# From attention to layers on eight cores: spreading the last inverse by TensorE, a new order of the final small operations, and the first own graph in halves

## What was changed

1. At the end of attention the last graph's inverses are no longer turned, stored and loaded. TensorE multiplies each column of `rinv`, broadcast to 128x128, by the identity into `p_e`; ScalarE copies `p_e` to `rinv_all`; VectorE's last two normalizations read `p_u` in PSUM, where before ScalarE took it to SBUF first.
2. The final small operations are put in another order: those on the sums come ahead of the wait for the squares, and `shift3_up` is computed beside `shift3`. One more link stands in the chain up to the power.
3. The first own graph's elu, transposes, residual, statistics and high part run in two halves. ScalarE writes the high part `hh` itself, in f16, and the f32 `z` after it. Its aggregation goes through both 128-row outputs for the first half of the tiles, then the second graph's transposes, then the second half, the diagonal terms and the low part. The second graph's elu and statistics move ahead, and ScalarE does its LayerNorm Relus ahead of the copy of the first aggregation.

```diff
@@ attend_block, TensorE
+                if b == B - 1:
+                    e.wait_ge(y_done, TILES)
+                    for k in range(T):
+                        mm = e.matmul(p_e[:, k * P:(k + 1) * P], rinv[:, k:k + 1].to_broadcast([P, P]), ident[:], start=True, stop=True)
+                    mm.then_inc(last_spread, 1)
+                    return
@@ attend_block, ScalarE
             def take(b, o):
-                if not here(b):
+                if b == B - 1 and o == 0:
+                    e.wait_ge(last_spread, 1)
+                    e.wait_ge(norm_done, KD * b)
+                    e.activation(rinv_all[:], p_e[:], ACT.Copy).then_inc(last_taken, 1)
+                if not 0 <= b < B - 1:
                     return
@@ attend_block, VectorE
+                if b == B - 1:
+                    e.wait_ge(last_taken, 1)
+                    e.wait_ge(square_done, (B - 3) * KD)
+                    e.wait_ge(*((u_first, B) if o == 0 else (pv_done, TILES)))
+                    e.tensor_tensor_reduce(u_of(b)[:, o, :], p_u[:, o, :], rinv_all[:], 1.0, 0.0, ALU.mult, ALU.add,
+                                           sum3[:, o, b - 1:b]).then_inc(norm_done, 1)
                     return
...
             e.wait_ge(norm_done, B * KD)
-            e.wait_ge(square_done, (B - 1) * KD)
...
             link(e.tensor_reduce(off, sum3[:], AX, ALU.add))
+            link(e.tensor_scalar(off, off, total, None, ALU.mult))
+            link(e.scalar_tensor_tensor(off, centre, -(B - 1.0) / B, off, ALU.mult, ALU.add))
+            link(e.tensor_tensor(ve3, off, off, ALU.mult))
+            link(e.scalar_tensor_tensor(ve3, variance, 1.0 / B, ve3, ALU.mult, ALU.subtract))
+            link(e.tensor_scalar(ve3, ve3, EPS, None, ALU.add))
+            link(e.tensor_tensor(mean, centre, off, ALU.add))
+            link(e.tensor_scalar(shift3_up, g3b3_sb[:, 1, :], 1.0, None, ALU.add))
+            e.wait_ge(square_done, (B - 1) * KD)
             link(e.tensor_reduce(spread, square3[:], AX, ALU.add))
...
+            link(e.scalar_tensor_tensor(ve3, spread, total, ve3, ALU.mult, ALU.add))
@@ layers_block, GpSimd
-            rstds(0)
+            for h in range(2):
+                mine = slice(h * T // 2, (h + 1) * T // 2)
+                e.wait_ge(first_var, h + 1)
+                e.tensor_tensor(rstd[:, mine], ve[:, mine], keep["minus_half"][:, mine], ALU.pow).then_inc(first_rstd, 1)
@@ layers_block, TensorE
+            def aggregate_first():
+
+                rows = [into(("agg", 0, d)) for d in range(KD)]
+                for g in range(2):
+                    e.wait_ge(first_hh, g + 1)
+                    for d in range(KD):
+                        for h, half in enumerate(halves):
+                            if g == 0 and d == 0:
+                                e.wait_ge(adjt_loaded[0][h], 16)
+                            for t in range(g * T // 2, (g + 1) * T // 2):
+                                e.matmul(rows[d][:, half], hh[0][:, t, cut(d)], adjt[0][:, t, half], skip_group_check=True,
+                                         start=(t == 0), stop=False)
+                    if g == 0:
+                        ups(1)
+                e.wait_ge(setup, 4)
+                for d in range(KD):
+                    for t in range(T):
+                        for dia in (diah, dial):
+                            e.matmul(rows[d][:, cut(t)], hh[0][:, t, cut(d)], dia[:], start=False, stop=False, skip_group_check=True)
+                e.wait_ge(hl_ready, ln(1, 0) + 1)
+                for d in range(KD):
+                    for h, half in enumerate(halves):
+                        for t in range(T):
+                            e.matmul(rows[d][:, half], hl[0][:, t, cut(d)], adjt[0][:, t, half], skip_group_check=True,
+                                     start=False, stop=False)
...
+                    mm.then_inc(bank_full, 1)
@@ layers_block, ScalarE
+            def first_h():
+
+                for h in range(2):
+                    e.wait_ge(first_shift, h + 1)
+                    for t in range(h * T // 2, (h + 1) * T // 2):
+                        last = e.activation(hh[0][:, t, :], zx[0][:, t, :], ACT.Relu, bias=shift[:, t:t + 1], scale=rstd[:, t:t + 1])
+                    last.then_inc(first_hh, 1)
+                for t in range(T):
+                    e.activation(z[:, t, :], zx[0][:, t, :], ACT.Relu, bias=shift[:, t:t + 1], scale=rstd[:, t:t + 1]).then_inc(h_ready, 1)
...
             def layer1(q):
                 n, m = ((1, 1), (2, 0))[q]
                 e.wait_ge(x_moved, q + 1)
+                if q == 0:
+                    h_values(n, m)
                 high(("agg", q, 0), zh[q][:, 0, :], tile(("agg", q, 0))[:])
                 if q == 1:
                     h_values(n, m)
                 high(("agg", q, 1), zh[q][:, 1, :], tile(("agg", q, 1))[:])
-                if q == 0:
-                    h_values(n, m)
-                else:
+                if q == 1:
                     h_high(n, m)
@@ layers_block, VectorE
+            def first_low():
+
+                e.wait_ge(first_hh, 2)
+                e.wait_ge(h_ready, T)
+                e.tensor_tensor(hl[0][:], z, hh[0][:], ALU.subtract).then_inc(hl_ready, 1)
+                e.sem_inc(hh_ready, 1)
...
-            elu_parts(0)
-            first_stats(0)
-            shifts(1, 0)
+            for g in range(2):
+                for k in range(KD):
+                    elu_part(0, k, slice(g * N // 2, (g + 1) * N // 2), KD * g + k)
+            first_x(0, 0)
+            first_half_stats(0)
+            first_x(0, 1)
+            first_half_stats(1)
+            first_shifts(0)
+            elu_part(1, 0, slice(0, N), 2 * KD)
+            first_shifts(1)
...
+            elu_part(1, 1, slice(0, N), 2 * KD + 1)
             identity_parts()
             weight_parts((0,))
-            h_high(1, 0)
-            h_low(1, 0)
-            elu_parts(1)
+            first_low()
+            first_stats(1)
             move_x(0)
             weight_parts((1, 2, 3))
```

More of the change, by code:

```diff
@@ L789, in attend_block @@
         rows_stored, rinv_loaded = sem("c_rows_stored"), sem("c_rinv_loaded")
+        last_spread, last_taken = sem("c_last_spread"), sem("c_last_taken")
         norm_done, st3_done, centre_done, square_done = (sem(f"c_{n}") for n in ("norm_done", "st3_done", "centre_done", "square_done"))
@@ L834, in _ @@
                         e.dma_start(dst, src.rearrange("(k p) o -> p k o", p=P)).then_inc(early_loaded, 16)
-            spread_inverse(B - 1)
             e.wait_ge(early_loaded, 16 * 6)
@@ L1117, in _ @@
             off, mean, spread, ve3, rstd3, moved = (sc3[:, n, :] for n in range(6))
+            scale3, shift3, shift3_up = (keep["norm3"][:, n, :] for n in range(3))
             link(e.tensor_reduce(off, sum3[:], AX, ALU.add))
-            link(e.tensor_reduce(spread, square3[:], AX, ALU.add))
-            link(e.tensor_scalar(off, off, total, None, ALU.mult))
-            link(e.tensor_scalar(spread, spread, total, EPS, ALU.mult, ALU.add))
-            link(e.scalar_tensor_tensor(off, centre, -(B - 1.0) / B, off, ALU.mult, ALU.add))
@@ L1127, in _ @@
             assert n[0] == FIN_VAR
             e.wait_ge(fin_pow, 1)
[L1129 to L1136, removed]
+            e.tensor_tensor(scale3, g3b3_sb[:, 0, :], rstd3, ALU.mult).then_inc(fin, 1)
@@ L1149, in layers_block @@
+            e.wait_ge(fin, FIN_VAR + 1)
+            e.tensor_tensor(moved, mean, scale3, ALU.mult).then_inc(fin, 1)
+            e.wait_ge(fin, FIN_VAR + 2)
+            e.tensor_tensor(shift3, g3b3_sb[:, 1, :], moved, ALU.subtract)
+            e.tensor_tensor(shift3_up, shift3_up, moved, ALU.subtract)
+FIN_VAR = 10
 def layers_block(nc, S, x, adj, adj_t, mask, b1c, b2r, b3r, eps, keep, ahead, early, out):
@@ L1156, in layers_block @@
     ups = lambda q: [("up", q, g) for g in range(2)]
-    order = ups(0)
+    order = ups(0) + ups(1)
     COVER, COVER_AT = (("mlp", 1, 1), ("pv", 0, T - 1)), 3
@@ L1161, in layers_block @@
         for d in range(KD):
-            order += [("agg", q, d)] + (ups(1) if (q, d) == (0, 0) else [])
+            order += [("agg", q, d)]
         order += [("hid", q, f) for f in range(KH)]
@@ L1241, in layers_block @@
         hi_done = sem("d_hi_done")
+        first_ends, first_var, first_rstd, first_shift, first_hh = (
+            sem(f"d_first_{n}") for n in ("ends", "var", "rstd", "shift", "hh"))
         hid32_done, hidh_done = sem("d_hid32_done"), sem("d_hidh_done")
@@ L1372, in by_rows, with first_ups @@
                             mm.then_inc(bank_full, 1)
+            def first_ups():
+                for g in range(2):
+                    dst = into(("up", 0, g))
+                    for k in range(KD):
+                        e.wait_ge(elu_up, KD * g + k + 1)
+                        for t in range(T // 2):
```

(88 more changed lines are left out.)

## What the kernel has to compute

```python
# --- layer 0 ---
h = jnp.maximum(_layernorm(x, axis=-1), 0.0)
# _L0_gnn_ref, cut:
Wh = jnp.einsum('bnf,of->bno', h, W)
att = (Wh @ a1)[:, :, None] + (Wh @ a2)[:, None, :]
att = _bn(att, g1, b1)
att = jnp.where(att >= 0, att, ALPHA * att)
att = _bn(att, g2, b2)
att = jax.nn.softmax(att, axis=2)
att = att * adj
h_prime = jnp.einsum('bij,bjo->bio', att, Wh)
h_prime = _bn(h_prime, g3, b3)
x = x + jax.nn.elu(h_prime)
# --- layer 1 ---
h = jnp.maximum(_layernorm(x, axis=-1), 0.0)
aggregated = jnp.einsum('bnm,bmd->bnd', adj, h)
z = (1.0 + eps) * h + aggregated
x = x + (jax.nn.relu(z @ W1 + b1) @ W2 + b2)
# --- layers 2 and 3: attention by similarity with a mask, and a linear graph convolution ---
```

## Baseline

| what | value |
|---|---|
| median of 3 runs | 1042.17 us (1040.53 to 1070.5) |
| the profiled execution | 1036.51 us, span of its slowest core 1034.7 us |
| cores | 1017.2 to 1034.7 us, granted clock 0.913 to 0.923 |
| PE busy | 889.6 us, 86% |
| DVE busy | 824.8 us, 80% |
| ACT busy | 676.3 us, 65% |
| POOL busy | 291.7 us, 28% |

### Its profile

How to read it: one execution, slowest core, us unless ns; L and a number is a source line. 1 busy time by engine, 2 the same in 40 slices (tenths; PEclk the granted TensorE clock), 3 DMA queues, 4 the chain that set the end, 5 groups by cost and what they waited for, 6 DMA issues and landing times. The chain is left out here.

```text
span 1034.7 us, 15059 instructions; the slowest of 8 cores (1017.2 to 1034.7 us)
## 1 busy us (share of the span) xinstructions
PE 889.6 (86%) x5764; PEld 549.5 (53%) x5764; DVE 824.8 (80%) x1223; ACT 676.3 (65%) x798; POOL 291.7 (28%) x122
## 2 busy tenths in 40 slices
PE   2999993671799999997979999999945999999988
PEld 2799992460344444443434444444423555766777
DVE  4777747797989999978959999999748746768752
ACT  3899972784867888766858888889531433353530
POOL 1112100000443344333524444555210030332420
PEclk9999995555899999997988999999967999999989
DMA  7588634652474666587996667666321001213001
GB/s 223 146 272 269 243 135 123 209 159 89 144 209 143 226 229 211 202 252 235 226 262 224 202 204 241 223 208 222 102 63 70 14 9 41 83 41 103 2 21 61
DMA packets 59288, 163.99 MB, mean 158 GB/s; under 512 B 5072, under 2 KB 28240, under 8 KB 55120
## 3 DMA queue, kind: packets, MB, share of 16 engines
q1 hardware_dynamic: 56816, 158.83, 47.7%
q0 software_dynamic: 2400, 4.19, 2.7%
HBM read 148.13 MB, written 19.07 MB: 162 GB/s over the span
## 5 line engine op out<-in xcount | busy, mean ns | idle before, releaser
L890 PE MATMUL c_p_u<-c_masked,wh 128*128 128x512 f32 x896 | 400.7, 602 | 16.5 <-DVE c_masked L1027 13.8
L890 PEld LDWEIGHTS c_p_u<-c_masked,wh 128*128 128x128 f32 x896 | 169.5, 193 | 220.5 <-issue 203.1
L846 POOL TENSOR_TENSOR c_acc<-c_acc,c_prob 128x1024 f32<-128x1024 f32 x48 | 151.3, 3152 | 201.9 <-DVE c_acc L846 184.8
L1027 DVE TENSOR_TENSOR c_masked<-c_prob,adjr 128x1024 f32<-128x1024 f32 x128 | 191.5, 1514 | 9.6 <-issue 8.0
L947 ACT ACTIVATE c_prob<-c_y,exp_bias,bend_sign 128x1024 f32<-128x1024 f32 x128 | 157.3, 1233 | 39.1 <-DVE c_y L1014 23.9
L930 ACT ACTIVATE c_y<-eb,relu_bias,relu_scale 128x1024 f32<-128x1024 f32 x128 | 156.0, 1233 | 17.0 <-PEq L330 15.4
L1014 DVE SCALAR_TENSOR_TENSOR c_y<-c_p_e,line_scale,c_y 128x1024 f32<-128x1024 f32 x128 | 158.7, 1269 | 3.5 <-ACT c_p_e L937 2.6
L846 POOL TENSOR_TENSOR c_acc<-c_prob 128x1024 f32<-128x1024 f32 x16 | 47.3, 2958 | 96.6 <-ACT c_prob L947 96.6
L282 PE MATMUL a_pw<-a_wt_hi,a_hth 128*128 128x256 f16 x256 | 70.4, 275 | 4.7 <-DVE a_htl L185 2.5
L229 ACT ACTIVATE a_h<-a_xin,a_shift,a_rstd 128x256 f32<-128x256 f32 x128 | 66.1, 599 | 12.6 <-DVE a_shift L179 12.6
L282 PE MATMUL a_pw<-a_wt_hi,a_htl 128*128 128x256 f16 x256 | 70.5, 275 | 0.0
(11 more groups left out here) (357 smaller groups left out, 1602.6 us busy)
## 6 DMA issues: line engine op xcount, KB each, us to landing
adjr<-in_adj_t SPq DMA_DIRECT2D x128, 512.0 KB, 5.0
a_xin<-in_x SPq DMA_DIRECT2D x16, 1024.0 KB, 9.2
wh_dram<-a_wh SPq DMA_DIRECT2D x16, 1024.0 KB, 10.8
wh<-wh_dram SPq DMA_DIRECT2D x16, 1024.0 KB, 7.8
b_tb<-tau_dram SPq DMA_DIRECT2D x16, 512.0 KB, 5.0
eb<-e_dram SPq DMA_DIRECT2D x16, 512.0 KB, 6.9
c_rinv_all<-z_dram SPq DMA_DIRECT2D x16, 512.0 KB, 4.7
adjr<-in_adj SPq DMA_DIRECT2D x16, 512.0 KB, 3.6
```

Of the source, the lines that this page charges most:

```text
L846: e.tensor_tensor(acc[:, b % 2, :], first, prob[:, g % PR, :], ALU.add).then_inc(acc_done, 1)
L890: mm = e.matmul(p_u[:, o, half(h)], w, p, start=(t == 0 and n < 2), stop=(t == T - 1 and n >= len(terms) - 2), skip_group_check=True)
L1027: e.tensor_tensor(masked[:, g % MR, :], prob[:, g % PR, :], adjr[:, g % ADJ, :], ALU.mult).then_inc(mask_done, 1)
```

## Expected

Latency was taken to bound the two edited stretches, where TensorE mostly stands still, and TensorE to bound as before from the first MLP product. Terms -4.2 + 3.6 = -0.6 us took 1042.2 to 1041.5 us, range 1035 to 1046.

## Measured

New time over old: 1.0054, so slower.

| | before | after |
|---|---|---|
| median of 18 runs each, same chip | 1039.76 us | 1044.4 us |
| ratio, with its 95% interval | | 1.0054 (1.0037 to 1.0070) |
| profiled execution, slowest core | 1034.7 us | 1042.9 us |
| PE, DVE, ACT busy on it | 889.6, 824.8, 676.3 us | 898.8, 825.3, 680.8 us |

The account below looks back on a forecast made before the run.

Parts of the forecast that it names:

- The end of attention: Last row-sum products to the layers' first Exp: direct PSUM reads and hidden small operations start the layers 4.2 us earlier.
- The layers' start: First Exp to first MLP product: aggregation starts earlier, but its copy waits behind ScalarE's Relus; 3.6 us lost.
- the last step: Layers' start, hidden products to first MLP product: from about +41.5 to about +54.5 us after the first Exp.
- The clock: Layers' start: TensorE's 7 us idle gap drops its granted clock to 0.50, costing the hidden products another 2 us.
- a sum of two terms: Whole kernel: -4.2 us at the end of attention plus 3.6 us at the layers' start gives -0.6 us.
- Within 2%: Whole kernel: time after the change stays within 2% of the time before, chance 0.98.

## Afterwards

### Why the prediction was wrong

The prediction was 1041.5 us, 0.6 us faster than before; measured was 5.6 us slower (ratio 1.0054, 1.0037 to 1.0070). The measured time lies in its range of 1035 to 1046, but the direction was wrong. That the range holds the time is partly luck: it reached only 3.8 us above its base of 1042.2, a median of three runs that lay 2.4 us above the later median of 18.

**The main cause.** The loss has two parts. With the layers' part of the change alone the kernel took 1.0042 of the time before (about 4.3 us), and 3.7 us of it stand between the layers' first Exp and their first MLP product: ScalarE's eight Relus stand ahead of a copy that TensorE needs. The rest is a loop of attention that took 461.5 us instead of 457.0 in the mean of the cores, although the change edits no instruction in it. What goes with it in every run is the length of TensorE's program behind the loop, 30 to 32 instructions more. It outweighs the 2.8 us gained at the end of attention: with that part alone the kernel took 1.0020 of the time before (0.9997 to 1.0044), not the 0.997 that its own stage gives.

**The end of attention: mechanism right, size too large.** Spreading the last inverse by TensorE was to save 4.2 us, read from one core, which took 20.0 us from its last row-sum products to the layers' first Exp. After the change the stage takes 15.9 us, so against that core the step holds. But the time before depends on a round trip through DRAM, and over the eight cores it was 18.0 to 20.6 us, 18.7 in the mean. After the change it is 15.9 us on each core. So the mean gain is 2.8 us; a row of one core was taken for the price of all. With 2.8 in place of 4.2, and the layers' loss of 3.7, the two edited stages already come to 0.9 us slower.

**The layers' start: mechanism right, the last step too short.** Predicted, from the first Exp: aggregation at +14 and done at +34.5, the second graph's Relus at +35, first copy done at +40.2, hidden products at +41.5, MLP at +54.5. The slowest core shows +14.8, +35.8, +35.2, +40.2, +41.5 and +55.8. From +14 and with the 20.1 us that it took before, the aggregation would have been done at +34.1; it took 21.1. Over the cores the MLP started at +54.2 to +55.8, 54.9 in the mean. The forecast of 3.6 us for this stage meets the mean of 3.7 in part by luck: on the slowest cores it was 4.9 (50.9 to 55.8). TensorE got its aggregation 3.8 us earlier and then idled for 5.7 us, because ScalarE had 4.04 us of Relus for the second graph in front of the copy that TensorE's next products need. With the two copies put ahead of the Relus, and nothing else changed, the MLP started at +47.7, TensorE idled 1.61 us, and the kernel took 0.9989 of the time before instead of 1.0054.

**The clock: mechanism right, size too small.** The gap let the granted clock fall from 1.00 to 0.50 (from 2.4 to 1.2 GHz), and 24 hidden products took 8.30 us instead of 5.18, so 3.1 us against the 2 us predicted. From the first hidden product to the first MLP product it was 14.3 us instead of 12.2 (806.83 to 819.01 before), so this stretch grew by 2.1 us. That this is near the predicted 2 us is chance: before, the stretch was held by the second graph's Relus and the copy behind them, not by the products. And 12.2 and 2 us behind +41.5 give +55.7, where the prediction had +54.5. The Trainium skill, TensorE: Matmul & The Clock Gate, section "Part 1: The HAM clock gate", says that the array's clock is gated to half when the engine has been idle and is released by activity; the trace agrees, 0.50 behind the gap and 1.00 where it was only 1.61 us long.

**The step that failed: a sum of two terms, with the attention loop at nothing.** The prediction added up -4.2 for the end of attention and +3.6 for the layers' start; it gave no term to the attention loop, and no reason for leaving it out. The loop's instructions are indeed the same. Still it was 459 to 462 us long in all five kernels that spread the last inverse by TensorE, and 457 to 458 us in the five that kept the DRAM way with at most seven instructions added to TensorE's stream. Three causes are excluded: the numbers of semaphores (0.9994 with two more of them), the new order of the small operations (0.9997) and the length of SyncE's stream (still 462.4 us with it restored).

The length of TensorE's stream is not excluded. The spread adds 30 instructions to it, as its eight f32 products run as 16 products with 16 weight loads and a transpose goes. The kernel before with 32 more fulfilled waits in TensorE's last stretch, and no other edit, took 1.0064 (1.0039 to 1.0088), and its loop 460.4 us, though the waits cost nothing at their own place. With seven such instructions it took 0.9991 (0.9971 to 1.0011), loop 457.1 us. So 32 more instructions behind the loop are enough to lengthen it, by about 3 us in that profile (the whole kernel by 2.0 us in the mean of the cores over six executions), without any work being done; seven are not. The program's length as a whole is not what counts: the layers' part alone also adds 30 instructions to it, but only two to TensorE's stream, and its loop took 458.2 us. In all six kernels with a long loop, and on all their cores, the profile lists 46 transfers of instructions on queue q8; in the five with a short one it lists 45. That the spread acts through the length, and not through its work, is likely and not shown: no run spreads the inverse with the stream kept as long as before. How a longer program reaches a loop ahead of the added instructions (where the programs lie in memory, or how they are fetched) stays open.

**What a long loop looks like.** With TensorE as the limit a graph takes 28.5 us. In the changed kernel 14 of the last 48 intervals were over 29.4 us, most often 30.3; before, 2 were. The rows of one such graph of the kernel after (core 2, timeline) are GpSimd's addition and VectorE's normalization:

```profile
657.66 2.35 POOL L846 TENSOR_TENSOR c_acc<-c_acc,c_prob 128x1024 f32<-128x1024 f32 x1 [3.71 <-DVE c_acc L846]
657.91 3.18 DVE L1082 CUSTOM_DVE_ANT_0 c_us<-c_us,c_rinv_all 128x1024 f32<-128x1024 f32 x1 [0.39 <-DMA c_rinv_all<-z_dram]
```

And the same place in a graph of 28.5 us of the kernel before (core 2):

```profile
640.50 1.21 DVE L1065 CUSTOM_DVE_ANT_0 c_us<-c_us,c_rinv_all 128x1024 f32<-128x1024 f32 x1
640.72 4.39 POOL L846 TENSOR_TENSOR c_acc<-c_acc,c_prob 128x1024 f32<-128x1024 f32 x1 [3.70 <-DVE c_acc L846]
```

In the fast graph VectorE starts first, and GpSimd's addition is the one that gets longer (4.39 us against a mean of 3.1). In the slow one VectorE waits 0.39 us for the spread inverses, GpSimd starts 0.25 us ahead of it, and VectorE's operation takes 3.18 us instead of 1.21. All 257 stretched normalizations of the eleven profiles began while an addition of GpSimd ran. VectorE then hands its results over late, and TensorE waits in that graph (waits of PE, total us, times, longest), where the fast graph has no such wait:

```profile
PE c_p_u L890 <- DVE c_ptl L1051: 0.9, 1, 0.9
PE c_p_u L890 <- ACT c_us L990: 0.4, 1, 0.4
```

The Trainium skill, SBUF — State Buffer, section "SBUF: two separate sides", says that VectorE, for an operation with two SBUF inputs, and a GpSimd operation that reads SBUF share a port pair as an exclusive lock, which the one that starts first keeps for its whole instruction. The rows agree: the one that came second took 3.18 and 4.39 us, and in the slow graph VectorE's operation ended 1.08 us after GpSimd's, about its usual length. Read so, the loop is a close race of a few tenths of a us, repeated in every graph. It fits that the way of the inverses through DRAM, from VectorE's copy of the turned rows to the landing of the spread ones, took 10.7 to 10.9 us in the mean of the last six graphs in the five kernels with a short loop, and 11.0 to 11.3 us in the six with a long one; which of the two brings the other is not shown. The stretching alone doesn't explain a slow graph: intervals with a stretched normalization took 29.0 us in the mean, those without 28.8. It goes with the long loops, and what makes a graph slow is not fully told by it.

**The chances.** "Within 2%" at 0.98 was right; the error is in the sign of a small sum. The two terms, -4.2 and +3.6, nearly cancelled, and each differed by over 1 us from core to core.

### What to carry to other kernels

When an engine's work is split to start the next engine earlier, follow the next engine's whole queue to its following wait: here TensorE started 3.8 us earlier and met a copy behind 4.04 us of Relus, and one order of ScalarE's instructions was worth 7.1 us. Take the price of a DMA round trip from all cores, not from the slowest one. And before a difference of less than half a per cent is put down to an edit, cut the stages on all cores and compare those that were not edited: an edit here moved an untouched loop by more than its own gain. When a run is to match another in the length of a program, count the instructions of both in the profile: seven were taken here for 30, and the cause that the run was to test seemed excluded.

### What the runs showed of the hardware

- Thirty-two waits that were long fulfilled, placed behind a loop, made the program 0.64% (0.39% to 0.88%) slower, with the loop itself longer (460.4 against 457.0 us); seven of them did not (0.9991, 0.9971 to 1.0011). Every kernel with a long loop had 30 to 32 more instructions of TensorE and 46 transfers on the instruction queue instead of 45.
- One product of f32 operands ran as two products and two weight loads (8 in the program, 16 and 16 in the trace).
- A gap of 5.7 us in TensorE's work was followed by 24 products that took 3.1 us longer, with the granted clock at 0.50 at first; behind one of 1.61 us it stayed at 1.00.
- Spreading the inverse by TensorE and ScalarE made the end of attention 15.9 us on all eight cores, where the way through DRAM varied from 18.0 to 20.6 us.
